# A deeper score ring and later reciprocals in a graph-attention and expert kernel

### Which function is being tuned?

```python
def gat_layer(x, adj, W, a_self, a_neigh, b):
    feat = jnp.einsum('nf,hfo->hno', x, W)
    attn_self = jnp.einsum('hno,ho->hn', feat, a_self)
    attn_neigh = jnp.einsum('hno,ho->hn', feat, a_neigh)
    e = attn_self[:, :, None] + attn_neigh[:, None, :]
    e = jax.nn.leaky_relu(e, 0.2)
    e = e + MASK_VAL * (1.0 - adj)[None, :, :]
    alpha = jax.nn.softmax(e, axis=-1)
    out = jnp.einsum('hnm,hmo->hno', alpha, feat) + b[:, None, :]
    out = jnp.transpose(out, (1, 0, 2)).reshape(out.shape[1], -1)
    return jax.nn.elu(out)

def per_graph(x, a):
    h = gat_layer(x, a, W0, a_self0, a_neigh0, b0)
    return gat_layer(h, a, W1, a_self1, a_neigh1, b1)
...
x = x + _L0_xattn_ref(ctx_512, _layernorm(x, axis=-1), ...)
x = x + _L0_ffn_ref(_layernorm(x, axis=-1), ...)
```

### What does the change do?

The ring has nine slots instead of five; the four new ones lie in space of their own, over buffers that are used after the attention. Reciprocals come ten tiles behind their head's first tile instead of eight, scalings and the ELU's exponentials one tile later. The row statistics of the last two graphs move from tiles 34 to 41 up to tiles 12 to 19, and their deviations join those of the second graph (ScalarE's square root, now at tile 22 instead of 11) in place of Newton steps spread over tiles 44 to 50. The early graphs' own Newton steps run in one place, `normal_deviation`. The masks of graphs 1 and 2 are made at other tiles, and eight small reductions become two.

```diff
-    RING = 5
+    RING = 9
...
-        ring = shared_space(RING * N).rearrange("p (s n) -> p s n", n=N)
+        ring_near = shared_space(5 * N).rearrange("p (s n) -> p s n", n=N)
...
+        with nc.sbuf_tensor("ring_far", [P, RING - 5, N], f32) as ring_far:
+            pass
+        ring = [ring_near[:, s, :] for s in range(5)] + [ring_far[:, s, :] for s in range(RING - 5)]
...
+        TURNED_LOW = [6] * (NU - 1) + [6]
+        TURN_LAG = [10] * (TILES // NC)
+        TURN_STEP = {NC * q + n: q for q, n in enumerate(TURN_LAG)}
+        ELU_STEP = {8 * p + TURN_LAG[2 * p + 1] + 8: p for p in range(TILES // 8 - 1)}
...
-                    pool.wait_ge(wa1_ready, 2 * KC)
-                    pool.wait_ge(inverse_ready, 2)
+                    pool.wait_ge(wa1_ready, 2)
...
-                for g, a in ((1, 22), (2, 2 * R), (3, 3 * R + 8)):
+                for g, a in ((1, 25), (2, R + 8), (3, 3 * R + 8)):
...
-                if r % 8 == 3 and 0 <= (r - 19) // 8 < TILES // 8:
-                    add_residual((r - 19) // 8)
+                if r - 1 in ELU_STEP:
+                    add_residual(ELU_STEP[r - 1])
...
-                if r % NC == 3 and 0 <= (r - 7) // NC < TILES // NC:
-                    value_step((r - 7) // NC)
-                if r % 8 == 4 and 0 <= (r - 12) // 8 < TILES // 8:
-                    elu_exp_step((r - 12) // 8)
+                if r % NC == 0 and 0 <= (r - 8) // NC < TILES // NC:
+                    value_step((r - 8) // NC)
+                if r % 8 == 5 and 0 <= (r - 13) // 8 < TILES // 8:
+                    elu_exp_step((r - 13) // 8)
...
-                if r == 11:
+                if r == 22:
                     act.wait_ge(var_done, 2)
-                    nc.scalar.activation(rstd[:, NC:2 * NC], rstd[:, NC:2 * NC], ACT.Sqrt).then_inc(std_done, 1)
+                    nc.scalar.activation(rstd[:, NC:TT], rstd[:, NC:TT], ACT.Sqrt).then_inc(std_done, 1)
...
+            def sum_products(n):
+
+                if n == 0:
+                    dve.wait_ge(products_ready, 2 * KC)
+                nc.vector.tensor_reduce(out=wa[:, 1:1 + KC, n * H:(n + 1) * H], in_=w1_products[:, n, :, :].rearrange("p k (h o) -> p k h o", h=H),
...
+            def normal_deviation(g):
+
+                a, b = NC * g, NC * (g + 1)
                 for t in range(a, b):
                     last = nc.vector.bn_aggr(mv[:, t, :], stats[:, t, :])
...
+                for _ in range(3):
+                    w = newton[:, 1, a:b]
+                    then(nc.vector.scalar_tensor_tensor(w, y, -0.5, y, ALU.mult, ALU.mult))
+                    then(nc.vector.tensor_tensor(w, w, v, ALU.mult))
+                    then(nc.vector.scalar_tensor_tensor(y, w, 1.5, y, ALU.add, ALU.mult))
...
-                if r % NC == 0 and 0 <= (r - 8) // NC < TILES // NC:
-                    reciprocal_step((r - 8) // NC)
-                if r % 8 == 2 and 0 <= (r - 18) // 8 < TILES // 8 - 1:
-                    elu_step((r - 18) // 8)
-                if 8 <= r < 8 + NC:
+                if r in TURN_STEP:
+                    reciprocal_step(TURN_STEP[r])
+                if r in ELU_STEP:
+                    elu_step(ELU_STEP[r])
+                if 8 <= r < 8 + TT - NC:
                     last = statistics(r - 4)
-                if r == 12:
+                if r == 20:
                     then(last)
-                    deviation(NC, 2 * NC)
-                if R + 2 <= r < R + 2 + 2 * NC:
-                    last = statistics(r - R - 2 + 2 * NC)
-                    if r == R + 1 + 2 * NC:
-                        then(last)
-                if 0 <= r - R - 12 < 8 and r % 2 == 0:
-                    later_deviation((r - R - 12) // 2)
-                if 16 <= r < 16 + 2 * KC:
-                    sum_product(r - 16)
+                    deviation(NC, TT)
+                if r in (21, 23):
+                    sum_products((r - 21) // 2)
...
-                if r == 20:
-                    inverse_deviation(NC, 2 * NC, 2).then_inc(inverse_ready, 1)
+                if r == 24:
+                    inverse_deviation(NC, TT, 2).then_inc(inverse_ready, 1)
```

More of the change, by code:

```diff
@@ L262, in gat_then_experts @@
         SPLIT_COLS = [(p, c, min(c + N, b)) for p, (a, b) in enumerate(PIECES) for c in range(a, b, N)]
-        TERMS_AT, TURN_AT, TURNED_AT, TURNED_LOW = 12, 13, (1, 3, 5, 7), 6
+        TERMS_AT, TURN_AT, TURNED_AT = 12, 13, (1, 3, 5, 7)
+        TURNED_LOW = [6] * (NU - 1) + [6]
+        TURN_LAG = [10] * (TILES // NC)
+        TURN_STEP = {NC * q + n: q for q, n in enumerate(TURN_LAG)}
+        ELU_STEP = {8 * p + TURN_LAG[2 * p + 1] + 8: p for p in range(TILES // 8 - 1)}
         FEATURES_AT = ((16, 19, 22, 25), (17, 21, 25, 29))
@@ L493, in from_max @@
                 pool.wait_ge(e_ready, r + 1)
-                nc.gpsimd.tensor_scalar(ring[:, r % RING, :], ring[:, r % RING, :], -1.0, mx[:, r % RING:r % RING + 1],
+                nc.gpsimd.tensor_scalar(ring[r % RING], ring[r % RING], -1.0, mx[:, r % RING:r % RING + 1],
                                         ALU.mult, ALU.add).then_inc(shifted, 1)
@@ L590, in _ @@
                     shared_x_low(r - TILES, r - TILES)
+            add_residual(TILES // 8 - 1)
             def shared_gate(s):
@@ L1024, in score_step @@
                 nc.vector.tensor_tensor_reduce(
-                    out=ring[:, slot, :], in0=z_ps[:, r % 2, :], in1=masks[UNITS[u][0]][:, c, :],
+                    out=ring[slot], in0=z_ps[:, r % 2, :], in1=masks[UNITS[u][0]][:, c, :],
                     scale=1.0, scalar=3.0e38, op0=ALU.add, op1=ALU.min,
@@ L1071, in normal_statistics @@
                     then(last)
-            def newton_first(a, b):
+            def normal_deviation(g):
+                a, b = NC * g, NC * (g + 1)
                 for t in range(a, b):
@@ L1113, in normal_step @@
                 if n == NC:
-                    newton_first(NC * g, NC * (g + 1))
-                if NC < n <= NC + 3:
-                    newton_round(NC * g, NC * (g + 1))
+                    normal_deviation(g)
                 if NORM_WRITE <= n < NORM_WRITE + NC:
@@ L1133, in _ @@
                     score_step(r)
-                if r % NC == 0 and 0 <= (r - 8) // NC < TILES // NC:
-                    reciprocal_step((r - 8) // NC)
-                if r % 8 == 2 and 0 <= (r - 18) // 8 < TILES // 8 - 1:
-                    elu_step((r - 18) // 8)
-                if 8 <= r < 8 + NC:
+                if r in TURN_STEP:
[3 more added lines that the diff above has]
+                if 8 <= r < 8 + TT - NC:
                     last = statistics(r - 4)
-                if r == 12:
+                if r == 20:
                     then(last)
-                    deviation(NC, 2 * NC)
-                if R + 2 <= r < R + 2 + 2 * NC:
-                    last = statistics(r - R - 2 + 2 * NC)
-                    if r == R + 1 + 2 * NC:
-                        then(last)
-                if 0 <= r - R - 12 < 8 and r % 2 == 0:
-                    later_deviation((r - R - 12) // 2)
-                if 16 <= r < 16 + 2 * KC:
-                    sum_product(r - 16)
+                    deviation(NC, TT)
+                if r in (21, 23):
+                    sum_products((r - 21) // 2)
                 if r == 25:
-                    dve.wait_ge(wa1_ready, 2 * KC)
+                    dve.wait_ge(wa1_ready, 2)
                     then(nc.vector.tensor_copy(wa_hi[:], wa[:, 1:1 + KC, :]))
                     nc.vector.tensor_tensor(wa_lo[:], wa[:, 1:1 + KC, :], wa_hi[:].bitcast(f32), ALU.subtract).then_inc(wa1_split, 1)
-                u, at = r // R + 1, r % R - TURNED_LOW
+                u, at = r // R + 1, r % R - TURNED_LOW[min(r // R + 1, NU - 1)]
                 if u < NU and UNITS[u][1] == 1 and at in TURNED_AT:
                     turned_low(u, TURNED_AT.index(at))
-                if r == 20:
-                    inverse_deviation(NC, 2 * NC, 2).then_inc(inverse_ready, 1)
+                if r == 24:
+                    inverse_deviation(NC, TT, 2).then_inc(inverse_ready, 1)
                 for g in EARLY:
@@ L1192, in _ @@
                 normal_statistics(LAST, c)
-            newton_first(LAST * NC, TT)
-            for _ in range(3):
-                newton_round(LAST * NC, TT)
+            normal_deviation(LAST)
             for c in range(NC):
@@ L1439, in transpose_step @@
                 for m in range(NC):
-                    last = nc.tensor.transpose(tr_ps[:, r % 2, m, :], ring[:, r % RING, m * P:(m + 1) * P], ident[:])
+                    last = nc.tensor.transpose(tr_ps[:, r % 2, m, :], ring[r % RING][:, m * P:(m + 1) * P], ident[:])
                 last.then_inc(T_done, 1)
```

### Where does the old version spend its time?

One profiled execution on the slowest core, in us unless ns is written; L12 is line 12 of the kernel. 1 busy time (PEld: TensorE's weight loads), 2 busy tenths in 40 slices (PEclk: granted clock), 3 DMA queues, 4 the chain that ended last, 5 costly groups with the idle time before them and its releaser, 6 DMA issues.

```text
span 1225.0 us, 26009 instructions
## 1 busy us (share of the span) xinstructions
PE 1166.3 (95%) x7702; PEld 1072.6 (88%) x7703; DVE 807.1 (66%) x1701; ACT 576.0 (47%) x1301; POOL 652.1 (53%) x778
## 2 busy tenths in 40 slices
PE   4898999999999999999999999999999999999994
PEld 2788999898999989999998989899989999999973
DVE  6789799989998796307979364453455555545551
ACT  3565578677756677434333353222333333333431
POOL 4673577557554656344554534454554545555553
PEclk8698999999999996999999999999999999999997
DMA  7211121221221241511211274654565666656643
GB/s 234 76 42 29 36 66 51 70 79 45 77 70 39 70 182 44 215 19 18 27 18 18 47 211 74 153 142 86 142 149 132 165 152 148 152 141 150 150 70 60
DMA packets 50465, 117.87 MB, mean 96 GB/s; under 512 B 10768, under 2 KB 11792, under 8 KB 50384
## 3 DMA queue, kind: packets, MB, share of 16 engines
q0 software_dynamic: 18608, 42.74, 19.7%
q1 hardware_dynamic: 31776, 74.10, 18.2%
HBM read 84.97 MB, written 31.85 MB: 95 GB/s over the span
## 4 chain that ended last, share of the span: by engine, by line
PE 77%; DVE 10%; issue 5%; POOL 3%; ACT 2%; DVEq 1%; DMA 1%; ACTq 0%; SPq 0%; POOLq 0%
PE o_ps L1455 14%; PE o_ps L1624 8%; PE o_ps L1625 7%; PE o_ps L1626 7%; PE tr_ps L1440 7%; PE f_ps L1639 5%; PE f_ps L1641 5%; PE f_ps L1640 5%; DVE attention L1024 2%; PE f_ps L1651 2%; PE tr_ps L1611 2%; PE tr_ps L1624 2%; PE tr_ps L1625 2%; PE tr_ps L1626 2%; ACT split L851 1%
## 5 line engine op out<-in xcount | busy, mean ns | idle before, releaser
L494 POOL TENSOR_SCALAR attention<-attention,mx 128x512 f32<-128x512 f32 x256 | 189.3, 742 | 173.7 <-DVE mx L1024 171.3
L1624 PE MATMUL o_ps<-split,xT_hi 128*128 (+1 forms) x696 | 232.7, 334 | 3.1 <-DVE xT_lo L1339 3.1
L1625 PE MATMUL o_ps<-split,xT_hi 128*128 (+1 forms) x696 | 225.3, 324 | 0.0
L1626 PE MATMUL o_ps<-split,xT_lo 128*128 (+1 forms) x696 | 224.2, 322 | 0.0
L644 POOL DMA_INDIRECT out_rows<-t_sb,sidx x71 | 119.9, 1689 | 171.1 <-DVE t_sb L1353 117.2
L708 ACT ACTIVATE attention<-tr_ps 128x512 f32<-128x512 f32 x256 | 152.4, 600 | 119.2 <-PE tr_ps L1440 117.3
L1013 DVE SCALAR_TENSOR_TENSOR f_ps<-f_ps,scol,t_sb 128x512 f32<-128x512 f32 x256 | 180.8, 752 | 12.9 <-ACT f_ps L701 7.3
L1440 PE MATMUL tr_ps<-ident,attention 128*128 128x128 f32 x1024 | 166.0, 287 | 15.6 <-POOL attention L494 10.2
L1335 DVE TENSOR_TENSOR hid<-sg,o_ps 128x352 f32<-128x352 f32 x71 | 36.9, 519 | 183.5 <-ACT sg L855 181.3
L1440 PEld LDWEIGHTS tr_ps<-ident,attention 128*128 128x128 f32 x1024 | 128.4, 161 | 19.2 <-POOL attention L494 16.0
L1455 PEld LDWEIGHTS o_ps<-feat_even,attention 128*128 128x128 f32 x1024 | 133.5, 200 | 11.4 <-issue 8.9
(11 more groups left out here) (253 smaller groups left out, 2185.6 us busy)
## 6 DMA issues: line engine op xcount, KB each, us to landing
w_stage<-in_experts SPq DMA_DIRECT2D x36, 704.0 KB, 5.6
t_sb<-t_rows SPq DMA_DIRECT2D x64, 256.0 KB, 3.2
w_stage<-in_experts SPq DMA_DIRECT2D x18, 768.0 KB, 6.6
x_sb<-in_x SPq DMA_DIRECT2D x4, 1024.0 KB, 7.8
out_rows<-x_sb SPq DMA_DIRECT2D x4, 1024.0 KB, 5.7
xn_rows<-x_sb SPq DMA_DIRECT2D x4, 1024.0 KB, 4.7
out_rows<-t_sb POOLq DMA_DIRECT2D x16, 256.0 KB, 4.1
out_rows<-t_sb,sidx POOLq DMA_INDIRECT x71, 4.9
```

The costliest lines, as they stand in the source:

```text
L494: nc.gpsimd.tensor_scalar(ring[:, r % RING, :], ring[:, r % RING, :], -1.0, mx[:, r % RING:r % RING + 1], ALU.mult, ALU.add).then_inc(shif ...
L1624: nc.tensor.matmul(bank, xT_hi[:, i, k, :], hi, start=(k == 0), stop=False)
L1625: nc.tensor.matmul(bank, xT_hi[:, i, k, :], lo, start=False, stop=False)
L1626: last = nc.tensor.matmul(bank, xT_lo[:, i, k, :], hi, start=False, stop=(k == KC - 1))
```

### How long did it take before?

| | |
|---|---|
| time before, median of 3 (lowest to highest) | 1227.85 us (1224.56 to 1229.69) |
| time of the profiled execution | 1226.73 us |
| its span | 1225.0 us |
| TensorE matmul busy | 1166.3 us (95%) |
| VectorE busy | 807.1 us (66%) |
| GpSimd busy | 652.1 us (53%) |
| ScalarE busy | 576.0 us (47%) |

### What was predicted before the run?

TensorE was taken to bind the attention except in four windows where it starves behind VectorE. Terms of 4, 3, 1.8 and about 0.5 us summed to 9.3 off 1227.85, giving 1218.5 us, range 1207 to 1231.

### Did it help?

The edit saved 1.2% of the run time.

The changed kernel takes 1211.2 us, median of four runs (1209.14 to 1213.92), against 1226.2 us of the kernel before, also of four. The ratio, estimated over all the runs, is 0.9882, with an interval of 0.9856 to 0.9908, no part of which reaches 1. That is 14.5 us less; the medians alone differ by 15.0. The profiled execution took 1213.92 us, with a span of 1212.2 us against 1225.0.

What follows compares the result with a forecast made beforehand.

Steps and rivals of the forecast that it cites:

- The term for the statistics and their Newton steps: Attention, 90 to 100 us: dropping the spread Newton steps and eight statistics from there gives 1.8 us.
- a way to end slower: Early attention: eight statistics in tiles 12 to 19, close reciprocal, late masks starve TensorE; about 1235 us; slower, chance 0.12.
- The square root: ScalarE, tile 11 to 22: square root no longer holds exponentials for statistics of tile 12; 3 of 6.7 us taken.
- The last unit: Burst in the last unit: running two tiles further ahead covers 2.5 us or more; 4 of 9.4 us taken.
- The middle: Middle of the attention: moved value steps give about 0.5 us.

Runs made afterwards that it cites:

- the early work alone: Kernel before with statistics, one square root at tile 22, two reductions, masks and joined Newton steps as changed; five slots, old lags: 1214.94 us, ratio 0.9914.

### Why was the prediction right, and where it was off?

The forecast was 1218.5 us, 9.3 less than 1227.85, with a range of 1207 to 1231. Measured were 1211.2 us against 1226.2, a ratio of 0.9882 or 14.5 us less. The direction and the range held. The sum was too small, one term of it was far off, and another came near its size by luck.

**Main cause.** In a few stretches of the attention VectorE, which feeds TensorE, is full; TensorE then waits for it and goes on in part at the low clock. The change takes work out of one such stretch and lets VectorE run further ahead. The largest single piece in the traces is tiles 32 to 48 of the 256, 35.5 us before and 29.7 after, and all of it lies in tiles 32 to 40 (19.8 and 14.1 us). There the row statistics of the last two graphs took 4.1 us of VectorE's time; VectorE was busy 18.4 us of the stretch before, and all 14.1 us of it after. With these statistics put back into the changed kernel (their Newton steps and the third graph's masks with them) tiles 32 to 48 take 35.4 us again; with them and ScalarE's square root alone moved in the kernel before, 29.4; with the square root alone moved, 35.6; and with the early work alone but the third graph's masks put back, 29.4. So the statistics set that stretch.

**How the whole gain divides.** The moved early work alone, with five slots and the old lags, gives 0.9914 of the time before (0.9887 to 0.9941); the nine slots and later reciprocals alone give 0.9936 (0.9909 to 0.9962); both give 0.9882. That is 10.5 and 7.8 us alone and 14.5 together. The intervals overlap, so neither which is larger nor whether the two overlap is settled by the times.

**The term for the statistics and their Newton steps, 1.8 us, was mis-sized.** It was priced by the matmuls missing between 90 and 100 us, as if TensorE bound the rest. VectorE did: it was busy in all of that slice, and what its extra work cost came out later too. A wait of TensorE of 3.56 us for VectorE's low part of a transposed block ends at 100.78 us, and from 100 to 110 us the granted clock was 0.54 and TensorE did 49 matmuls against 83 of the steady state. The stretch gave 5.7 us. The Newton steps are not part of it: they began at 112.37 us, and tiles 40 to 48, where they ran, took 15.7 us with and without them.

**What the statistics cost in their new place was put at nothing in the sum.** It stood only as a way to end slower: eight more statistics in tiles 12 to 19, the deviations close behind the square root, and masks ending two tiles before use would starve TensorE early. In part this came. Tiles 16 to 32 take 32.3 to 32.8 us in six kernels with the statistics there, and 37.7 in a seventh; in the two with the square root moved and the statistics at their old place they take 29.2 and 29.6. VectorE also waits 3.1 us for a mask of the second graph, in the changed kernel and in that with the square root alone moved, and not in the kernel before. So moving the statistics was worth less than 5.7 us on the whole: 2.6 us between the changed kernel and the same with them put back (0.9882 and 0.9903), and 3.4 between the square root moved alone and with them (0.9990 and 0.9962), with overlapping intervals in both pairs.

**The square root, 3 us.** It was to leave ScalarE free for the exponentials. Tiles 8 to 16 did become shorter: 24.2 and 21.2 us in the two kernels with the square root at tile 11, and 13.1 to 17.1 in the nine with it at tile 22. But tiles 16 to 32 became longer, from 25.8 to 32.7 us in the changed kernel, so that 3.6 us were left of both; that this is near 3 is luck. Moved alone, the square root leaves the time at 0.9990 (0.9965 to 1.0014), so what it is worth by itself stays open.

**The last unit, 4 us by two more tiles of lookahead.** It gave 2.4 us in the profiled execution (58.6 to 56.2). The lookahead shows in tiles 236 to 240: 5.9 us in the three kernels with reciprocals ten tiles behind, 7.1 to 7.3 in the eight others, so it was worth 1.2 us. The burst that follows, tiles 240 to 244, it did not cover: 12.0 us before and 12.6 after, and 10.9 to 12.6 over all eleven kernels. In it the chain of work that ended last goes through VectorE's Newton steps: in the kernel before spread between score builds, from 450.75 to 459.37 us, in the changed one joined, from 440.43 to 443.92. Kernels with five slots took 52.9 to 58.6 us for the whole unit, kernels with nine 52.9 to 56.2. The rest follows the granted clock, which was 0.79 to 0.82 where the unit took 56.2 to 58.6 us and 0.87 to 0.90 where it took 52.9 to 55.0; no kernel kept the clock up.

**The middle, about 0.5 us.** It gave 1.7. The three kernels with reciprocals ten tiles behind took 297.7 to 297.9 us for tiles 48 to 224; all others 299.1 to 299.4, also the one with nine slots and the old lag. The wait was named rightly as the reciprocal's: VectorE's time in it fell from 39.0 to 9.0 us, and with nine slots but the old lag it was 38.7. Most of what it no longer waits there it now waits elsewhere, 28.2 us for ScalarE's slope rows.

**The clock.** A granted clock of 1.00 is the level of 2.4 GHz and one of 0.50 that of 1.2, so the share of a stretch at the low level is twice what is missing to 1. Before that is 0.66 of 15.3, 0.34 of 49.9, 0.28 of 35.5 and 0.40 of 58.6 us, 60 us in all; after, 0.76 of 16.2, 0.14 of 46.3, none of 29.8 and 0.36 of 56.2, 39 us. At the low level a tile takes 2.45 us and at the full level most often 1.28, so 21 us less of it can be worth up to 10 us of the 12 by which the attention ended earlier. That is an upper estimate, as part of this time TensorE waited. In tiles 32 to 40 how low the clock was made little difference: three kernels with the statistics there took 19.7 to 19.8 us at granted clocks of 0.74, 0.83 and 0.83. The fourth, with nine slots and the late reciprocals alone, took 17.0 us at full clock, with VectorE full there too; how its 2.7 us divide between lookahead and clock is open.

The clock also bears on the scatter: up to tile 12 three kernels have the same instructions (the early work alone, and the same with the reductions or the third masks put back), yet tiles 0 to 8 took 18.6, 14.5 and 13.4 us in them, at granted clocks of 0.54, 0.74 and 0.80. The Trainium skill, "TensorE: Matmul & The Clock Gate", section "What's actually happening", says that the low rate is the default, that activity releases it, and that the number of slow matmuls at a kernel's start differs from run to run. These three traces differ in the same way, though in a stretch that begins some 27 us after the start.

**What stays open.** The early work alone gives 0.9914, its statistics with the square root 0.9962. Of the three other parts, put back one at a time, none loses the difference: the reductions 0.9922, the third graph's masks 0.9902, the joined Newton steps 0.9935, with overlapping intervals. The ten times of the last of these lie in two groups, 1213.8 to 1216.0 us at mean clocks of 0.979 to 0.981 and 1219.7 to 1221.0 at 0.971 to 0.975, so its ratio hangs on how many fell in each. Whether small shifts add up or the Newton steps carry part of it was not settled.

### What carries over to other kernels?

Where an engine that feeds TensorE has side work to do, ask where the feeder is full, and count the work's own time there: row statistics of 0.69 us each lengthened a stretch with a full VectorE by 5.7 us. Then count what they cost in the new place, here about 3 us, so that the move was worth 2.6 to 3.4 us by the times. Above all, do not put such work in front of a short operation that TensorE waits for in order: TensorE stood for 3.56 us and then ran some tiles at half the pace. Before deepening a buffer, look at what else ties the producer to the consumer: nine slots without the later reciprocal changed nothing in the steady stretch. When single traces differ by which stretches ran at the low clock, trust the stretches that repeat over several kernels (29 or 35 us; 297.8 or 299.3 us) and not those that scatter.

### What did the runs show of the hardware?

A tiny VectorE operation can last as long as a GpSimd one beside it. In the kernel before, adding the epsilon to four variances (128x4) took 1.33 us from 45.30 us, and ended as a GpSimd product (from 45.32, 1.28 us) ended; in the changed kernel the same operation on 128x12 took 0.17 us from 60.51 us, when no GpSimd instruction ran (one ended at 60.37, the next began at 61.38). The Newton step of the last unit shows it too, in the changed kernel:

```profile
440.64 1.28 POOL L566 TENSOR_TENSOR split<-w_stage,split 128x512 fp32r<-128x512 f32 x1
...
440.73 1.21 DVE L1089 TENSOR_SCALAR newton<-newton 128x4 int32<-128x4 int32 x1
441.97 0.17 DVE L1090 TENSOR_SCALAR rstd<-newton 128x4 int32<-128x4 int32 x1
```

The first of two like operations took 1.21 us beside the GpSimd subtraction and the second, after it, 0.17. The Trainium skill, "SBUF — State Buffer", section "Who interferes with whom", says that VectorE and GpSimd take turns on a shared pair of memory ports, held for a whole instruction, and that `tensor_scalar` can be among the operations that need it. Both traces agree, as each long operation ends within 0.03 us of the GpSimd one beside it.
